# Attention with experts behind it: VectorE's order around the scaling of k0, the sum of q1 and the block turn

## What was changed

In every step with attention, VectorE's list goes in another order: the scaling of k0 stands between the masks of the second group's first and second bank, the sum of q1 stands ahead of the turn of q0 and k0, and the scale of the second group's gate stands behind the scaling of q1. No instruction is added or taken away.

```diff
@@ -1759,13 +1759,15 @@
                 sums(s, 1)
                 if attn_on:
                     gate_scale(u, 0, u_first)
-                    mask_max(u, 1, 1 - par, u_first)
+                    mask_max(u, 1, 1 - par, u_first, (0,))
                 scale(s, 1, attn_on)
+                if attn_on:
+                    mask_max(u, 1, 1 - par, u_first, (1,))
+                sums(s, 2)
                 turn_blocks(s, 0, attn_on)
-                sums(s, 2)
+                scale(s, 2, attn_on)
                 if attn_on:
                     gate_scale(u, 1, u_first)
-                scale(s, 2, attn_on)
                 sums(s, 3)
                 scale(s, 3, attn_on)
                 turn_blocks(s, 1, attn_on)
```

## The program it belongs to

```python
q = (x @ Wq.T).reshape(b, n, H, DH).transpose(0, 2, 1, 3)
kv = x @ Wkv.T
...
q = _l2norm(q) * q_scale
k = _l2norm(k) * k_scale
...
sim = jnp.einsum('bhnid,bhnjd->bhnij', qb * SCALE, kw)
sim = jnp.where(mask, sim, jnp.finfo(sim.dtype).min)
attn = jax.nn.softmax(sim, axis=-1)
o = jnp.einsum('bhnij,bhnjd->bhnid', attn, vw).reshape(b, H, n, DH)
gates = jax.nn.sigmoid(jnp.einsum('bnd,hd->bhn', x, Wg) + bg[None, :, None])
o = o * gates[..., None]
```

## Baseline

| what | value |
|---|---|
| time, median of 3 runs | 1571.25 us |
| the profiled execution: its time, its span | 1572.43 us, 1570.7 us |
| TensorE matmul busy | 1520.1 us (97%) |
| VectorE, ScalarE, GpSimd busy | 954.0, 761.1, 777.3 us |
| ScalarE exponentials of a head (L999), 256 in all | mean 499 ns of one |
| GpSimd power (L775), 128 in all | mean 1030 ns of one |
| idle of GpSimd before L775, ended by VectorE's limited sum | 387.6 of 392.9 us |
| idle of VectorE before L1551, ended by GpSimd's power | 103.6 us |
| idle of TensorE before L1308, ended by VectorE's scaling | 5.9 of 10.3 us |

### One profiled run, no edit

How to read it: one execution, slowest core, us unless ns; L and a number is a source line. 1 busy time by engine, 2 the same in 40 slices (tenths; PEclk the granted TensorE clock), 3 DMA queues, 4 the chain that set the end, 5 groups by cost and what they waited for, 6 DMA issues and landing times.

```text
span 1570.7 us, 32266 instructions
## 1 busy us (share of the span) xinstructions
PE 1520.1 (97%) x9138; PEld 1327.7 (85%) x9139; DVE 954.0 (61%) x2563; ACT 761.1 (48%) x1690; POOL 777.3 (49%) x701
## 2 busy tenths in 40 slices
PE   7799999999999999999999999988899999999997
PEld 6698898889888888888988898887788888888886
DVE  5556655666566556665665566658555555555476
ACT  4444444444444444444444444446555555555454
POOL 3344445454444544544545445443455555555376
PEclk9899999999999999999999999999999999999999
DMA  8533333333333332333233323368788888988995
GB/s 284 163 100 111 119 115 94 107 111 119 97 97 117 114 107 87 124 116 107 87 114 114 119 87 111 116 210 221 132 216 229 220 217 221 226 219 212 282 365 194
DMA packets 147043, 243.41 MB, mean 155 GB/s; under 512 B 16863, under 2 KB 66527, under 8 KB 146417
## 3 DMA queue, kind: packets, MB, share of 16 engines
q1 hardware_dynamic: 125440, 201.89, 39.2%
q0 software_dynamic: 20064, 40.86, 14.0%
q10 hardware_dynamic: 1488, 0.04, 0.1%
HBM read 161.59 MB, written 90.58 MB: 161 GB/s over the span
## 4 chain that ended last, share of the span: by engine, by line
PE 52%; issue 20%; POOL 11%; ACT 6%; DMA 5%; DVE 3%; SPq 1%; ACTq 0%; POOLq 0%; DVEq 0%
PE bank L1308 17%; PE bank L1231 15%; PE bank L1372 7%; PE bank L1259 7%; POOL kTl L790 3%; POOL pp L781 3%; ACT qkT L987 3%; POOL rnorm L775 3%; ACT kTh L993 2%; PE bank L1207 2%; PE bank L1359 2%; DVE qkn L1551 1%; DMA w_raw<-in_w2T 1%; PE bank L1242 1%; DMA passing<-in_wqkvT 1%
## 5 line engine op out<-in xcount | busy, mean ns | idle before, releaser
L1308 PE MATMUL bank<-wh,xh 128*128 128x512 f32 (+2 forms) x896 | 339.5, 379 | 10.3 <-DVE qkn L1551 5.9
L1308 PE MATMUL bank<-wl,xh 128*128 128x512 f32 (+2 forms) x896 | 327.9, 366 | 0.0
L1308 PE MATMUL bank<-wh,xl 128*128 128x512 f32 (+2 forms) x896 | 327.0, 365 | 0.0
L775 POOL TENSOR_TENSOR rnorm<-ssmax,nhalf 128x4 f32<-128x4 f32 x128 | 131.8, 1030 | 392.9 <-DVE ssmax L1543 387.6
L1308 PEld LDWEIGHTS bank<-wh,xh 128*128 128x128 f32 x896 | 170.2, 190 | 52.9 <-DVE qkn L1551 27.4
L999 ACT ACTIVATE pp<-pp,neg_mx 128x256 f32<-128x256 f32 x256 | 127.2, 499 | 171.2 <-DVE neg_mx L1583 171.2
L1308 PEld LDWEIGHTS bank<-wh,xl 128*128 128x128 f32 x896 | 169.9, 190 | 28.7
L1308 PEld LDWEIGHTS bank<-wl,xh 128*128 128x128 f32 x896 | 170.3, 190 | 21.2
L1014 ACT ACTIVATE oh<-bank 128x512 fp32r<-128x512 f32 x64 | 38.2, 597 | 248.3 <-PE bank L1372 248.3
L1551 DVE TENSOR_TENSOR qkn<-bank,rnorm 128x512 f32<-128x512 f32 x128 | 88.3, 690 | 103.6 <-POOL rnorm L775 103.6
L1395 PE MATMUL bank<-woh,oh 128*128 128x256 f32 (+1 forms) x512 | 146.5, 286 | 1.8 <-DVE xr L1616 1.8
(11 more groups left out here) (225 smaller groups left out, 3822.0 us busy)
## 6 DMA issues: line engine op xcount, KB each, us to landing
w_raw<-in_w2T SPq DMA_DIRECT2D x71, 512.0 KB
qk_d<-tq SPq DMA_DIRECT2D x64, 512.0 KB, 2.6
qkT<-qk_d SPq DMA_DIRECT2D x256, 128.0 KB, 2.9
eo_d<-zero_d SPq DMA_DIRECT2D x36, 256.0 KB
xt<-in_xT SPq DMA_DIRECT2D x33, 256.0 KB, 3.2
xr<-in_x SPq DMA_DIRECT2D x32, 256.0 KB, 2.6
x_d<-xr SPq DMA_DIRECT2D x32, 256.0 KB, 2.1
eo_d<-xr SPq DMA_DIRECT2D x32, 256.0 KB, 2.3
```

Source lines behind the costliest of these rows:

```text
L775: pool.tensor_tensor(rnorm[:, :], ssmax[:, :], nhalf[:, :], ALU.pow).then_inc(rn_s, 1)
L1308: mm = pe.matmul(b[:, 0:n], a[:, par, c, :], wt[:, c, cols], start=(c == 0 and k == 0), stop=(c == DC - 1 and k == 2))
```

## A guess before measuring

TensorE looks full but waits once a step at v0, behind VectorE's chain to the scaling of q1. A loss of 0.2 us in each of 31 steps, 6 us, gave 1577 us, range 1571 to 1582; slower had chance 0.63.

## Timing with the edit

Run time went up by 0.52%.

The kernel after takes 1580.13 us (median of 5 runs, 1577.53 to 1581.06), the kernel before 1571.5 us beside it. The ratio is 1.0052, with a 95% interval of 1.0038 to 1.0067. The two profiled executions differ by 8.6 us of span (1570.7 and 1579.3).

A forecast was written before the change was run, and what follows sets the result against it.

The forecast's parts named there:

- every step to gain or lose the same: VectorE's chain into the product for v0, in each attention step: whatever it gains or loses, each step gains or loses.
- the readers of the normalisation have slack: GpSimd's second normalisation: the gate's scale delays it by over a microsecond, which its readers have as slack.
- The squares: ScalarE, behind the exponentials: squares end at 538.42, so q1's sum starts at about 538.45 against 538.51, nearly nothing won.
- The turn in the power's shadow: VectorE, from q1's limit to its scaling: 1.60 us with the turn against 1.37 today, 0.2 us more than the shadow holds.
- TensorE waits at v0 all the same: TensorE, each attention step: the product for k1 can start some 0.3 us sooner, but TensorE then still waits at v0.

## Review

### Why the prediction was right, and where it was not

The forecast was 1577 us with a range of 1571 to 1582, and slower; measured were 1580.13 us. The direction and the range held. The sum behind them had one term too large and left the larger cause out, so the nearness of the number is partly luck.

**The cause of most of the loss.** The gate's scale behind the scaling of q1 makes GpSimd's second normalisation wait 1.3 us in each step, and the power and scaling of k1 come 1.25 us later (8.42 to 9.67 us after the first mask of the second group, which is called the mark of a step). With this line moved alone in the kernel before, the kernel took 1575.48 us against 1567.94 for the kernel before beside it, a ratio of 1.0051 (1.0033 to 1.0069), that of the whole change being 1.0052, and the steps from 6 to 31 took no longer (792.95 us against 793.06). The prediction took every step to gain or lose the same, said that the readers of the normalisation have slack, and stopped there. In a steady step that is so. It failed at two places that happen once, which hold 6.0 of the 8.6 us by one trace of the kernel before, and 4.9 of 8.9 by a second:

- In the first step with attention, TensorE's products with v write into a bank from which VectorE first has to read weights, and it does so behind k1's turn. The wait grew from 1.5 to 2.6 us, and behind it the granted clock stood at 0.50 (1.2 GHz) where it had been 1.00. The step took 2.94 us more (32.98 and 35.92). With the old order in this step alone it took 32.99 us again, though the time of that kernel, 1577.37 us with a ratio of 1.0055, doesn't show the gain. The Trainium skill, in "TensorE: Matmul & The Clock Gate", section "What's actually happening", says that the gate follows how busy the array has lately been and that activity releases the throttle; the trace agrees, with 0.50 behind the two waits and 0.93 in the 2 us after, in which TensorE was busy.
- At the end of the attention, the 1 MB load of the shared expert's weights is issued behind the transfers of k1's turn, 1.3 us later against the mark, and its data were read 2.5 us later. The other 1.2 us are a longer way from issue to landing, whose cause wasn't found. From the mark of step 31 to the last tile's products with v the kernel lost 3.06 us (2.0 against a second trace of before). With this load issued ahead of two smaller ones, that stretch fell from 43.41 to 38.72 us and the kernel took 1573.43 us, a ratio of 1.0036.

How much of the end hangs on the gate's line is less clear. With that line put back in the kernel after, k1 was scaled at 8.9 us and the first step lost only 0.66 us, but the end stayed at 43.90 us. In that kernel k1 was still 0.5 us late. Nor was it faster: it took 1579.66 us (ratio 1.0069), as the gate's two small instructions then stood ahead of the scaling of q1 and a steady step took 31.93 us, where it took 31.80 in the kernel after.

**The squares.** The prediction said that the earlier place of the sum of q1 wins nearly nothing: the masks split around the scaling of k0 delay the exponentials, and the squares that the sum needs stand behind these on ScalarE. That was right. The sum was put 3.41 us after the mark and came at 3.36 to 3.44 (3.54 in step 1), where it stood at 3.47 from step 6 on. With both pairs of masks ahead of the scaling of k0 again it came at 3.07 us, the steady step fell from 31.80 to 31.47 us, and the kernel took 1569.36 us, a ratio of 1.0010 (0.9998 to 1.0021) in spite of the losses at both ends. That puts a price of 0.33 us a step on the split, more than the early sum is worth against before (0.25 us, from 31.72).

**The turn in the power's shadow.** The forecast was that the turn, put between the limit behind the sum and the scaling of q1, takes 0.2 us more than GpSimd's power, which runs beside it, can hide. The path was right, its size was not: 0.2 us a step were forecast, and from step 6 on it was 0.08 (1.94 us in 25 steps). The forecast's own terms give less, too: 1.60 less 1.37 is 0.23 us, and the sum's start 0.06 us sooner makes it 0.17. The mis-sized term is the way from the limit to the scaling of q1, put at 1.60 us: it took 1.49 us (543.67 to 545.16), as the turn started 0.04 us behind the limit's end and not 0.15, and the scaling 0.03 us behind the turn. Before, it took 1.37 us. In steps of odd number q1 came 0.11 us later, in those of even number 0.05. Only in steps 2 to 5, where q1 had been scaled at 5.35 us, was it 0.28; why these steps were quicker before is open.

**TensorE waits at v0 all the same.** The prediction let the product for k1 start 0.3 us sooner and gave nothing for it. Right: it starts 0.31 us sooner (2.13 to 1.82 us after the mark), and the wait in front of v0 went from 0.23 to 0.69 us.

So 31 times 0.2 us, 6 us, was the sum forecast; measured were 3.05 us in the 29 steps from 2 to 30 and 6.0 us at the two ends. By luck the term that was too large (by 3 us) made up for half of the one that was missing.

### What to carry to other kernels

A move that has slack in a steady step must be looked at in the first and last pass of the loop as well, where the same instruction stands in front of other work (weights to prepare, loads of the next stage): two such places cost here up to twice what the 29 steps between them did (6.0 and 3.05 us). An instruction moved to fill a gap has to be followed through every engine behind it; here VectorE's early scaling held up ScalarE's exponentials, and these the very squares that the early sum needed. Cut both traces at the same marks before explaining a difference: a table of stretches shows at once whether a loss is spread or sits in one place.

### What the runs showed of the hardware

- A wait just longer cost TensorE more than its own length. With idle gaps of 1.5 us (two traces), of 0.2 and 1.5 us (one) and of 0.5 and 1.8 us (one) in the first step with attention the granted clock stayed at 1.00. With 0.5 and 2.6 us or 0.9 and 2.6 us (two traces each) it was 0.50 from 72 to 74 us. There 1.1 us more of waiting, together with 0.7 us at v0, became 2.94 us of step, while 0.3 us more at either place, with the clock at 1.00, became 0.66 us. At the end of the attention the clock was at 0.50 in the first 2 us of products behind a wait of 3.7 to 8.1 us (seven traces).
- The 1 MB load took 10.6 and 11.0 us from issue to landing in the two traces of the kernel before, and 11.8 to 12.5 us in the five kernels that issued it 0.7 to 1.3 us later against the mark. Why a later issue takes longer to land wasn't found; ahead of the rows it took 9.4 us. The Trainium skill, in "DMA: Bandwidth & Descriptors", section "Issuing engines are not separate DMA queues", says that transfers started by ScalarE, SyncE or GpSimd run on the same 16 DMA engines and interleave; that the load landed sooner with 512 KB less ahead of it agrees with this.
- The turn (1.25 us) started 0.23 us behind the end of the scaling when it stood next to it, with that scaling named as what ended the gap, but 0.04 us behind the end of the limit when the sum and the limit stood between. A gap read ahead of an instruction doesn't move with it.
